# Shared experts of four token blocks run behind the last block's ranks, from features kept in memory

## Chip, cores and metric

One core of one Trainium2 chip runs the whole program in one launch. The metric is the device time of that launch in microseconds (us). TensorE (matrix products), VectorE, ScalarE and GpSimd run side by side, each in the order of its own instruction list; SP issues most transfers. They wait for one another through semaphores.

## The reference

The input x has 64 sequences of 64 tokens with 256 features, 4096 tokens in all. Two residual layers follow each other, and each is an attention and a mixture of experts:

```python
x = x + attn(cond_moe(x, cond_64))                 # 8 experts, top 2, two shared ones; 16 heads of 16
a = cond2(x, bias, mask, null_kv=cond_64)          # 16 heads of 64, one key and value, causal, layernorm
x = x + ffn(a)
# ffn: router of 64 experts in 8 groups, 4 groups kept, top 8, weights normalized times 2.5
scores = sigmoid(a @ router_w.T)
routed = sum over the 8 chosen e of w_e * relu2(a @ up_w[e]) @ down_w[e]        # 256 -> 128 -> 256
shared = relu2(a @ shared_up_w) @ shared_down_w                                 # 256 -> 512 -> 256
ffn = routed + shared                              # relu2(v) = max(v, 0)^2
```

The change touches when `shared` is computed for half of the tokens.

## The kernel before

Four phases follow each other: the first experts, the first attention, the second attention with the router and the shared experts of the last layer (`attention2`), and the routed experts (`slot_experts`). The tokens form 8 blocks of 512 (`NB`), a block has 4 tiles of 128. The residual stream of all tokens, `acc`, stays on chip.

The second attention is one list of steps m = 0 to 82, written out without a loop on every engine. A block has 8 steps, i = m % 8: steps 2t and 2t + 1 are the two halves (8 of 16 heads each) of tile t. For each half TensorE makes the scores (`scores`, two steps ahead), VectorE adds the bias and subtracts the maximum (`shift`), ScalarE takes the exponential, VectorE sums (`row_sums`), GpSimd normalizes (L1542), TensorE transposes (L1605) and multiplies with the values (L1614), ScalarE copies the result (`output`, L1804), and after both halves TensorE projects (L1625) and VectorE takes the tile's statistics (`projected`).

Into the same steps go the queries and keys of the next block (L1665 and others) and, one block late, the routing of block r by its age, the number of steps since block r ended (age = m - 8(r+1)):

- age 1 to 3: the attention's output is normalized to features z, transposed (L1676) and copied to `zT` by ScalarE (`z_features_0`, L1868) and VectorE (`z_features_1`, L2067);
- age 4: router logits (`logits`), ScalarE's exponential, VectorE's scores; ages 5 to 9: choice of groups and experts, weights, ranks (`ranks`, `take_ranks`), slots of all rows;
- ages 4, 5, 6, 6: the four up projections of the shared experts (`shared_up`, L1695), one of 128 hidden columns each, from `zT`; ScalarE takes relu and square (`square`, L1879 and L1881) into `h_`;
- ages 9 and 11: the two halves of the down projection (`shared_down`, L1719), each two tiles; VectorE adds them to `acc` at ages 10 and 12 (`add_shared`, L2128);
- ages 7 to 10: ScalarE stages each tile's features eightfold (`stage_z`, L1886); ages 9 to 11: VectorE stages the weights (`stage_weights`, L2199); ages 10 to 15: GpSimd sends the 32 pieces of a block's rows to their slots in memory (`send`, L1555), 6, 6, 5, 5, 5 and 5 a step.

Results that aren't the attention's own go through two PSUM banks in turn. `pieces` lists them by step; `place` gives each its bank and its count there, and TensorE waits in `opened` until the bank's last user has freed it:

```python
(("Z", r, 0), ("Z", r, 1), ("Q", nxt, 0, 1), ("D", b - 2, 1)),
(("L", r), ("U", r, 0)),
...
place[piece] = len(place) % 2, len(place) // 2 + 1
```

After step 63 only the routing of the last blocks is left: the tail. SP waits there for the statistics of the last tile, loads the 8 MB of expert up weights (L1496), and as soon as regions of `wide` come free the down weights: first `EARLY` = 30 experts where features, hidden values and the shared experts' weights stood (L1503, when all additions are done), then 16 where rows were staged (L1511). ScalarE loads the last 18 in the next phase. The next phase starts when every engine has reached the end of this one.

## Time and profile before

| | us |
|---|---|
| median of 3 runs | 1971.69 |
| lowest and highest | 1963.74, 1972.11 |
| the profiled execution's own time | 1962.36 |
| its span, first to last instruction | 1960.6 |
| second attention, first to last normalizing | 611.0 to 1185.4 |
| expert phase's first read | 1313.55 |

| engine | busy us | share of the span |
|---|---|---|
| TensorE | 1487.3 | 76% |
| VectorE | 1139.8 | 58% |
| GpSimd | 985.4 | 50% |
| ScalarE | 757.0 | 39% |

The shares are means over four phases with different limits, so they don't say what the change is worth: it acts on the second attention alone, and there differently on its steps and on its tail. TensorE's mean granted clock is 0.888 of full.

### The profile page before, as it was taken

The numbers are of one execution on the slowest core, as the hardware profiler recorded it, in microseconds if no ns is written. First come the engines' busy times: TensorE is split into PE (matmuls) and PEld (weight loads), VectorE is DVE, ScalarE is ACT, GpSimd is POOL, SyncE is SP. The second block draws the span as 40 slices with busy tenths as digits, with TensorE's granted clock in tenths as the row PEclk, the third lists the DMA queues.
The fourth block names the chain that finished last, engine by engine and source line by source line (L and its number), as shares of the span: only waits on it lengthen the run. The fifth ranks groups of instructions, "written<-read, shape, count | busy, mean of one in ns | idle before, by whom it ended". The sixth has DMA issues, their size and how long they took to land. (4 is left out here: it accounts for less than half of the span.)

```text
span 1960.6 us, 35193 instructions
## 1 busy us (share of the span) xinstructions
PE 1487.3 (76%) x11884; PEld 1178.8 (60%) x11885; DVE 1139.8 (58%) x2699; ACT 757.0 (39%) x1346; POOL 985.4 (50%) x922
## 2 busy tenths in 40 slices
PE   6867885778887998988988987207887866776773
PEld 4667783555554776766766764106776766666662
DVE  6545553898765477767777787402333544454445
ACT  3323331444533555646556444203333333332331
POOL 4654455656641114464555646544555555455553
PEclk9879996989998998999999998658899888989887
DMA  9954443589740001121111115374444766666545
GB/s 300 290 183 146 131 133 105 171 229 316 222 120 23 1 2 47 42 74 47 55 55 50 70 49 213 121 234 137 135 149 140 222 203 203 208 209 197 187 145 174
DMA packets 193523, 281.23 MB, mean 143 GB/s; under 512 B 28515, under 2 KB 160240, under 8 KB 190582
## 3 DMA queue, kind: packets, MB, share of 16 engines
q1 hardware_dynamic: 145446, 155.12, 27.7%
q0 software_dynamic: 34560, 84.30, 12.1%
q10 hardware_dynamic: 13392, 40.11, 6.2%
q8 instruction: 82, 1.34, 0.3%
q14 instruction: 43, 0.35, 0.1%
HBM read 137.66 MB, written 152.25 MB: 148 GB/s over the span
## 5 line engine op out<-in xcount | busy, mean ns | idle before, releaser
L2395 POOL DMA_INDIRECT y_rows<-se_ys,se_yidx x320 | 325.3, 1017 | 312.2 <-issue 276.0
L1555 POOL DMA_INDIRECT x_slots<-wide,a_sidx x256 | 257.8, 1007 | 94.5 <-issue 71.2
L2424 PE MATMUL ps<-wide,se_hT 128*128 x640 | 184.8, 440 | 101.4 <-ACT se_hT L2475 92.8
L1542 POOL TENSOR_TENSOR flat<-flat,a_rs 128x512 f32<-128x512 f32 x64 | 70.1, 1095 | 280.8 <-DVE a_rs L2039 279.7
L2424 PEld LDWEIGHTS ps<-wide,se_hT 128*128 128x128 f32 x640 | 134.8, 222 | 125.4 <-issue 105.9
L2541 DVE SCALAR_TENSOR_TENSOR se_h<-ps,se_h 128x512 f32<-128x512 f32 x80 | 55.4, 692 | 209.2 <-ACT se_h L2479 194.1
L2455 PE MATMUL ps<-w_up,se_xsT 128*128 x1280 | 169.8, 289 | 5.9 <-issue 5.1
L2455 PEld LDWEIGHTS ps<-w_up,se_xsT 128*128 128x128 f32 x1280 | 159.9, 203 | 13.2 <-issue 12.7
L2436 PE MATMUL ps<-ident,se_xs 128*128 128x128 f32 x640 | 93.8, 295 | 62.2 <-DMA se_xs<-x_slots 60.8
L1665 PE MATMUL ps<-w_up 128*128 128x256 f32 x448 | 118.2, 414 | 29.4 <-ACT flat L1868 22.5
L2472 ACT COPY se_xsT<-ps 128x512 f32<-128x512 f32 x80 | 46.9, 587 | 218.9 <-PE ps L2436 114.8
L2436 PEld LDWEIGHTS ps<-ident,se_xs 128*128 128x128 f32 x640 | 85.2, 156 | 73.9 <-issue 64.1
L1625 PE MATMUL ps<-w_up,flat 128*128 128x256 f32 x512 | 117.0, 382 | 5.4 <-ACT flat L1804 3.6
L1665 PEld LDWEIGHTS ps<-w_up 128*128 128x128 f32 x448 | 88.1, 204 | 47.8 <-ACT flat L1868 23.6
L491 POOL DMA_INDIRECT y_rows<-wide,e_tail_i x80 | 79.9, 998 | 72.7 <-DVE wide L946 50.5
L2479 ACT ACTIVATE se_h<-ps 128x512 f32<-128x512 f32 x80 | 47.8, 598 | 166.9 <-remote 100.0
L1625 PEld LDWEIGHTS ps<-w_up,flat 128*128 128x128 f32 x512 | 96.5, 191 | 25.6 <-issue 8.9
L1029 POOL TENSOR_TENSOR flat<-flat,a_mx 128x1024 f32<-128x1024 f32 x32 | 60.9, 1903 | 100.8 <-DVE a_mx L1240 100.8
L2550 DVE TENSOR_SCALAR se_ys<-ps,se_tail 128x256 f32<-128x256 f32 x160 | 69.9, 478 | 64.8 <-PE ps L2424 51.5
L2444 PE MATMUL ps<-ident,se_h 128*128 128x128 f32 x320 | 52.7, 290 | 41.5 <-DVE se_h L2541 40.6
L2485 ACT ACTIVATE se_ys<-ps,se_tail 128x256 f32<-128x256 f32 x160 | 66.9, 471 | 43.7 <-PE ps L2424 37.3
L213 PE MATMUL ps<-wide 128*128 128x512 f32 x128 | 67.2, 654 | 18.5 <-DVE wide L951 9.4
(373 smaller groups left out, 3591.5 us busy)
## 6 DMA issues: line engine op xcount, KB each, us to landing
x_slots<-wide SPq DMA_DIRECT2D x50, 1032.0 KB, 13.6
se_xs<-x_slots SPq DMA_DIRECT2D x80, 516.0 KB
se_got<-y_rows ACTq DMA_DIRECT2D x56, 512.0 KB
wide<-x_slots SPq DMA_DIRECT2D x20, 516.0 KB
e_xr<-in_x SPq DMA_DIRECT2D x16, 512.0 KB
w_up<-in_up SPq DMA_DIRECT2D x8, 1024.0 KB
wide<-in_down SPq DMA_DIRECT2D x5, 1024.0 KB
y_rows<-se_ys,se_yidx POOLq DMA_INDIRECT x320
```

The lines of the kernel that those rows point to most:

```text
L213: last = pe.matmul(bank, w[:, c, m * P:(m + 1) * P], hT[:, c, :], start=(c == 0), stop=(c == C - 1))
L491: pool.indirect_dma_start(out=y1_rows[g // GPB], out_offset=bass.IndirectOffsetOnAxis(ap=tail_i[:, g % TR1, b:b + 1], axis=0), in_=ys[g % ...
L1542: pool.tensor_tensor(pn[:, m % 2].rearrange("p j h k -> p h j k"), sc[:, m % 2, :, :, 0:S], rs[:, m % 2].rearrange("p (h j) -> p h j", h=2 ...
L1555: pool.indirect_dma_start(out=x_slots, out_offset=bass.IndirectOffsetOnAxis(ap=sidx[:, r % 2, t, k_:k_ + 1], axis=0), in_=stage[:, t, k_, ...
L1625: last = pe.matmul(ps[:, 7, 0:D], oT[:, j, :], wo[:, j, :], start=(j == 0), stop=(j == J2 - 1))
L1665: last = pe.matmul(bank[:, a * 2 * P:(a + 1) * 2 * P], wq[:, c, (2 * jj + a) * P:(2 * jj + a + 1) * P], xT_[:, c, u * 2 * P:(u + 1) * 2 * ...
L2395: pool.indirect_dma_start(out=y_rows, out_offset=bass.IndirectOffsetOnAxis(ap=yidx[:, (w - 2) % TR, b:b + 1], axis=0), in_=ys[:, (w - 2) % ...
L2424: last = pe.matmul(y_bank(w, side)[:, (b % 2) * D:(b % 2 + 1) * D], hT[:, b, :], w_dn[:, bass.ds(e[b], 1), :].rearrange("p o n -> p (o n)" ...
L2436: last = pe.transpose(ps[:, b // 2, (b % 2 * C + c) * P:(b % 2 * C + c + 1) * P], xs[:, w % XR, b, c * P:(c + 1) * P], ident[:])
L2455: last = pe.matmul(z_bank[:, b * P:(b + 1) * P], xsT[:, (w - 1) % 2, b, c, :], w_up[:, bass.ds(e[b], 1), c, :].rearrange("p o m -> p (o m) ...
L2485: last = act.activation(ys[:, (w - 2) % TR, b, :], y_bank(w, 0)[:, b * D:(b + 1) * D], ACT.Copy, scale=tail[:, (w - 2) % TR, b, 1:2])
L2550: last = dve.tensor_scalar(ys[:, (w - 2) % TR, b, :], y_bank(w, 1)[:, (b - 2) * D:(b - 1) * D], tail[:, (w - 2) % TR, b, 1:2], None, ALU.mult)
```

## The change

For blocks 3 to 6 (`LATE`) the four up projections, squares, two down halves and additions leave the steps. In their place SP copies `zT` to memory (`z_late`, 512 KB a block) once both halves of it stand; the next block's `zT` is written only when that copy is out. After the last tile's statistics SP loads the four copies back, ahead of the up weights, into regions that held the output, the transposed and the normalized probabilities and the scores. Block 7's two down halves move from steps 73 and 75 to step 71, one ahead of its ranks and one behind. Behind all steps TensorE then runs, for each of the four blocks, four up projections and two down halves (`late_down`, over six banks that the attention has left); ScalarE squares them, the first eight between its `stage_z` of block 7; VectorE adds all ten halves behind its tables (`add_late`). The down weights that go where `h_` and the shared weights stand wait until then (`EARLY_PARTS`), behind SP's other loads. Some semaphores are merged into others.

```diff
+        EARLY_PARTS = ((0, 8), (16, 20), (28, 30), (8, 16), (20, 28))
...
+            LATE = (3, 4, 5, 6)
+            LATE_DOWN = (NB - 1, *LATE)
+            late_zT = [flat[:, lo_:lo_ + C * BT].rearrange("p (c t) -> p c t", c=C) for lo_ in (0, 4096, 5120, 6144)]
+            late_bank = (0, 1, 2, 3, 6, 7)
+            squared = [r for r in range(NB - 1) if r not in LATE] + list(LATE_DOWN)
...
             def present(piece):
+                if piece[0] == "U" and piece[1] in LATE or piece[0] == "D" and piece[1] in LATE_DOWN:
+                    return False
...
+            for r in LATE:
+                for i in range(SH2):
+                    place["U", r, i] = len(place) % 2, len(place) // 2 + 1
...
             def sync_program(sp):
...
+                for n, r in enumerate(LATE):
+                    for c in range(C):
+                        bank, count = place["Z", r, c]
+                        sp.wait_ge(freed[bank], count)
+                    sp.dma_start(z_late[n], zT.rearrange("p c t -> p (c t)")).then_inc(z_out, 16)
+                sp.wait_ge(z_out, len(LATE) * 16)
                 sp.wait_ge(tile_done, NT)
+                for n in range(len(LATE)):
+                    sp.dma_start(late_zT[n].rearrange("p c t -> p (c t)"), z_late[n]).then_inc(z_back, 16)
...
-                for e in range(0, EARLY, WCOLS):
-                    sp.dma_start(w_dn[:, e:min(e + WCOLS, EARLY)], down2[:, e:min(e + WCOLS, EARLY)]).then_inc(wd_in, 16)
+                for lo_, hi_ in EARLY_PARTS[:3]:
+                    sp.dma_start(w_dn[:, lo_:hi_], down2[:, lo_:hi_]).then_inc(wd_in, 16)
...
+                sp.wait_ge(late_ps, 2 * len(LATE_DOWN))
+                for lo_, hi_ in EARLY_PARTS[3:]:
+                    sp.dma_start(w_dn[:, lo_:hi_], down2[:, lo_:hi_]).then_inc(wd_in, 16)
...
+                def late_down(k):
+                    r, half = LATE_DOWN[k // 2], k % 2
+                    bank = ps[:, late_bank[k % len(late_bank)], :]
+                    pe.wait_ge(h_ready, (squared.index(r) + 1) * SH2)
+                    wait(pe, late_added, k - len(late_bank) + 1)
...
+                        if b == NB:
+                            late_down(0)
                         ranks(b - 1)
+                        if b == NB:
+                            late_down(1)
...
+                pe.wait_ge(tile_done, NT)
+                pe.wait_ge(z_back, len(LATE) * 16)
+                for n, r in enumerate(LATE):
+                    for i in range(SH2):
+                        shared_up(r, i, late_zT[n])
+                    for half in range(2):
+                        late_down(2 * (n + 1) + half)
...
                     elif age in (7, 8, 9, 10):
-                        stage_z(r, (7, 8, 9, 10).index(age))
+                        t = age - 7
+                        stage_z(r, t)
+                        if r == NB - 1:
+                            for late in late_squares[2 * t:2 * t + 2]:
+                                square(*late)
...
+                for k in range(2 * len(LATE_DOWN)):
+                    add_late(k)
```

## Rows read from the trace of the kernel before

**Rows 1.** Windows: start:end, length, each engine's busy us (instructions), granted clock, DMA share, GB/s.

```profile
658.45:724.25 65.80, 62.45 (x577) 46.10 (x576) 39.68 (x110) 36.55 (x74) 8.59 (x9) 0.97 0.01 1
...
961.53:1041.26 79.73, 71.81 (x611) 52.98 (x610) 58.99 (x156) 43.91 (x80) 41.03 (x41) 0.96 0.15 54
...
1005.12:1043.20 38.08, 36.55 (x311) 26.13 (x310) 26.14 (x81) 18.77 (x36) 20.48 (x21) 1.00 0.17 60
```

**Rows 2.** Timeline of GpSimd, normalizing: start, length, line, count [idle before, releaser].

```profile
1030.44 1.10 POOL L1542 TENSOR_TENSOR flat<-flat,a_rs 128x512 f32<-128x512 f32 x1 [0.17 <-issue]
...
1041.26 1.04 POOL L1542 TENSOR_TENSOR flat<-flat,a_rs 128x512 f32<-128x512 f32 x1 [3.24 <-DVE a_rs L2039]
```

**Rows 3.** Timeline, steps 6 and 7 of the same block (TensorE, GpSimd).

```profile
1033.01 1.98 PE L1695 MATMUL ps<-flat,wide 128*128 128x512 f32 x4 [1.11 <-ACT wide L1879]
...
1037.05 0.96 POOL L1555 DMA_INDIRECT x_slots<-wide,a_sidx  x1 [0.30 <-issue]
...
1038.28 0.60 PE L1605 MATMUL ps<-ident,flat 128*128 128x128 f32 x4
```

**Rows 4.** Timeline, steps 1 and 2 of the same block (TensorE, ScalarE).

```profile
977.49 1.99 PE L1665 MATMUL ps<-w_up 128*128 128x256 f32 x8
...
980.17 3.72 PE L1719 MATMUL ps<-wide 128*128 128x256 f32 x16 [0.25 <-ACT w_up L1850]
...
982.36 1.90 ACT L1886 COPY wide<-wide 128x2048 f32<-128x2048 f32 x1
...
986.80 0.67 ACT L1804 ACTIVATE flat<-ps,a_vnull 128x512 f32<-128x512 f32 x1
...
987.63 2.54 PE L1625 MATMUL ps<-w_up,flat 128*128 128x256 f32 x11
```

**Rows 5.** Timeline, step 3 and the start of step 4.

```profile
999.42 0.58 ACT L1868 COPY flat<-ps 128x512 f32<-128x512 f32 x1 [5.00 <-remote]
...
1000.06 3.78 PE L1665 MATMUL ps<-w_up 128*128 128x256 f32 x8 [5.49 <-ACT flat L1868]
1003.63 4.16 PE L1719 MATMUL ps<-wide 128*128 128x256 f32 x16
1007.63 0.60 PE L1605 MATMUL ps<-ident,flat 128*128 128x128 f32 x4
```

**Rows 6.** Timeline of the tail (VectorE, TensorE, GpSimd, SP's queue).

```profile
1201.86 0.18 DVE L2049 BATCH_NORM_AGGREGATE a_mvb<-a_bst 128x2 f32<-128x6 f32 x1
...
1210.37 4.97 PE L1719 MATMUL ps<-wide 128*128 128x256 f32 x16 [0.34 <-ACT flat L1868]
...
1247.13 0.29 DVE L2111 TENSOR_SCALAR a_sel<-flat 128x256 bf16<-128x256 f32 x1 [9.02 <-issue]
...
1249.41 9.37 PE L1719 MATMUL ps<-wide 128*128 128x256 f32 x32
...
1262.25 0.96 POOL L1555 DMA_INDIRECT x_slots<-wide,a_sidx  x1 [16.49 <-DVE wide L2199]
...
1313.55 0.25 SPq L2374 DMA_DIRECT2D se_be_row<-block_expert  x1
```

**Rows 7.** Windows of the tail, columns as in rows 1.

```profile
1226.00:1249.00 23.00, 0.82 (x4) 0.27 (x3) 2.87 (x17) 9.73 (x12) 15.19 (x16) 0.59 0.45 171
...
1262.00:1303.00 41.00, 0.00 (x0) 0.00 (x0) 7.59 (x12) 0.00 (x0) 31.29 (x32) 0.53 0.83 235
...
1307.00:1308.00 1.00, 0.00 (x0) 0.00 (x0) 0.00 (x0) 0.00 (x0) 0.00 (x0) 0.50 0.00 0
```

**Rows 8.** Groups by line, five blocks from 780 to 1180: busy us, mean ns | idle before.

```profile
L1881 ACT ACTIVATE wide<-wide 128x512 f32<-128x512 f32 x21 | 13.2, 630 | 0.7
L1879 ACT ACTIVATE wide<-ps 128x512 f32<-128x512 f32 x21 | 12.5, 597 | 26.1 <-PE ps L1695 26.1
...
L2128 DVE TENSOR_TENSOR acc<-ps,acc 128x512 f32<-128x512 f32 x10 | 6.6, 665 | 2.9 <-PE ps L1719 2.9
```

**Rows 9.** Transfers by line, whole run: count, KB each, us from issue to landing.

```profile
wide<-in_up2s SPq DMA_DIRECT2D x1, 512.0 KB, 3.1
```

More of the change, by code:

```diff
@@ L1228, in item @@
                         last.then_inc(item_out, 1)
+                st = Steps(dve, dve_step)
                 def add_bias(n):
@@ L1460, in attention2 @@
                         place[piece] = len(place) % 2, len(place) // 2 + 1
+            last_in_step = [max(count for at_, count in place.values() if at_ == bank) for bank in range(2)]
+            for r in LATE:
+                for i in range(SH2):
+                    place["U", r, i] = len(place) % 2, len(place) // 2 + 1
             def routed(m):
@@ L1500, in sync_program @@
                 for bank in range(2):
-                    sp.wait_ge(freed[bank], max(count for at_, count in place.values() if at_ == bank))
-                for e in range(0, EARLY, WCOLS):
-                    sp.dma_start(w_dn[:, e:min(e + WCOLS, EARLY)], down2[:, e:min(e + WCOLS, EARLY)]).then_inc(wd_in, 16)
+                    sp.wait_ge(freed[bank], last_in_step[bank])
+                for lo_, hi_ in EARLY_PARTS[:3]:
+                    sp.dma_start(w_dn[:, lo_:hi_], down2[:, lo_:hi_]).then_inc(wd_in, 16)
                 sp.wait_ge(tables, 1)
@@ L1688, in logits, with shared_up @@
                     last.then_inc(done, 1)
-                def shared_up(r, i):
-                    if not present(("U", r, i)):
+                def shared_up(r, i, rows=zT):
+                    if ("U", r, i) not in place or rows is zT and r in LATE:
                         return
@@ L1694, in shared_up @@
                     for c in range(C):
-                        last = pe.matmul(bank, w_su[:, i, c, :], zT[:, c, :], start=(c == 0), stop=(c == C - 1))
+                        last = pe.matmul(bank, w_su[:, i, c, :], rows[:, c, :], start=(c == 0), stop=(c == C - 1))
                     last.then_inc(done, 1)
+                def late_down(k):
[3 more added lines that the diff above has]
+                    wait(pe, late_added, k - len(late_bank) + 1)
+                    for a in range(2):
+                        t = 2 * half + a
+                        for i in range(SH2):
+                            last = pe.matmul(bank[:, a * D:(a + 1) * D], h_[:, i, t * P:(t + 1) * P],
+                                             w_sd[:, i, :], start=(i == 0), stop=(i == SH2 - 1))
+                    last.then_inc(late_ps, 1)
                 def ranks(r):
@@ L1769, in tensor_program @@
                         project(m // 2 - 1)
+                pe.wait_ge(tile_done, NT)
+                pe.wait_ge(z_back, len(LATE) * 16)
+                for n, r in enumerate(LATE):
+                    for i in range(SH2):
+                        shared_up(r, i, late_zT[n])
+                    for half in range(2):
+                        late_down(2 * (n + 1) + half)
             def act_constants(act):
@@ L1875, in exp_logits @@
                                    scale=-1.0).then_inc(done, 1)
+                late_squares = [(r, i) for r in LATE for i in range(SH2)]
                 def square(r, i):
@@ L1897, in route @@
                         exp_logits(r)
-                        square(r, 0)
-                    elif age == 5:
+                        if r not in LATE:
+                            square(r, 0)
+                    elif age == 5 and r not in LATE:
                         square(r, 1)
-                    elif age == 6:
+                    elif age == 6 and r not in LATE:
                         square(r, 2)
@@ L1940, in scalar_program @@
                         normalized(b + 2, 0)
+                for late in late_squares[2 * TPB:]:
+                    square(*late)
             def dve_constants(dve):
@@ L2122, in weigh, with add_late @@
                                               ALU.mult))
+                def add_late(k):
+                    r, half = LATE_DOWN[k // 2], k % 2
+                    dve.wait_ge(late_ps, k + 1)
+                    a_ = acc[:, r * TPB + 2 * half:r * TPB + 2 * half + 2, :].rearrange("p t d -> p (t d)")
+                    dve.tensor_tensor(a_, ps[:, late_bank[k % len(late_bank)], :], a_, ALU.add).then_inc(late_added, 1)
                 def add_shared(r, half):
+                    if r in LATE_DOWN:
+                        return
                     bank, count = place["D", r, half]
```

41 lines of the change are left out of this document (21 added, 20 removed).

## The prediction

> **What bounds the kernel now.** I read the windows by stage first, then the timeline of one block and of the tail, then the groups by line. In the windows the reader should see that a block of 512 tokens whose predecessor is being routed takes 79.7 us, against 65.8 us for the one in which nothing is sent yet, and that TensorE is busy 71.8 of the 79.7 us, VectorE 59.0, GpSimd 41.0 [rows 1]. Then GpSimd's normalising of the probabilities, which opens every half tile: from the first of the eight steps to the first of the next block, at 1041.26, it is those 79.7 us, and where it is early TensorE is what the step waits for: step 7's is started at 1030.44, over by 1031.5, and TensorE transposes it only at 1038.28 [rows 2, 3]. So TensorE sets most steps, but not all. In step 2 the output projection starts at 987.63, just as ScalarE's copy of the attention output ends (986.80 + 0.67 us), and that copy is late because ScalarE staged rows for 1.90 us at 982.36, not because of TensorE [rows 4]. In step 3 ScalarE waits 5.0 us for a result of TensorE that the matmul rows show finished by then; after it TensorE runs at the granted clock of the lower level, 1.2 GHz (a 3.78 us group that takes 1.99 elsewhere) [rows 4, 5].
>
> The second place is the tail behind the last attention tile, of 111.7 us: from its last statistics (1201.86) to the first read of the expert stage (1313.55) [rows 6]. A chain on VectorE sets it up to 1262.25, when GpSimd can send block 7's first rows; then 32 sends of 1.27 us follow, to about 1303, and no byte moves after 1307, and some 7 us of barrier remain [rows 6, 7]. From 1262 to 1303 TensorE and ScalarE do nothing at all [rows 7]. Within that chain VectorE waits 9.02 us in one place for its own previous instruction [rows 6]; in the 23 us from 1226 it is busy 2.9 [rows 7]. No row says why.
>
> **The change part by part.** *Removed from the steps.* For blocks 3 to 6: four up projections, two down projections, eight ScalarE squares, two VectorE additions each. An up projection is 1.98 us with its drain, 1.8 from start to start [rows 3], a down half 3.7 to 4.2 [rows 4, 5], a square 0.60 + 0.63, an addition 0.67 [rows 8]. TensorE loses 4 x 1.9 + 2 x 3.8 = 15 us a block. What that is worth, by step:
> - Step 1, the first down half (3.72 us): nothing. ScalarE's order of table load, stage copy and output copy isn't touched, so the projection of step 2 still starts at about 987.5 [rows 4].
> - Step 3, the second down half: it runs 1003.63 to 1007.79, and step 4's transposes follow at 1007.63 [rows 5]: 3.8 us.
> - Steps 4 to 6, the up projections: 1.8 + 1.8 + (2 x 1.8 + 1.11 of waiting for a square) = 8.3 us [rows 3].
>
> Together 12.1 us of TensorE. Two others now come first. VectorE is busy 26.1 of the 38.1 us that follow 1005.12 [rows 1], and six waits make 10.4 of the rest; a hand-over of 0.7 us from ScalarE's exponential in each of four steps and 0.5 for the logits remain, so it can gain 7.1 + 0.7 (the addition) = 7.8. GpSimd works in order: five sends of 1.27 and a normalising of 1.2 are 7.6 us a step, and with step 4 earlier by 1.4 us the next block's normalising can't start before about 1034, against 1041.26: 7.3 [rows 2, 3]. So 7.3 us a block. Block 4's steps still hold a down half of block 2 (up projections alone go): 4.9 by the same working. Sum over the four blocks 4.9 + 3 x 7.3 = **27 us off**. The bounds: 0, if ScalarE and VectorE set the steps; 4 x 12 = 48, if the 5 us wait of step 3 goes too.
>
> *Added in the steps.* Four copies of the features to memory (512 KB each). A load of 512 KB lands in 3.1 us [rows 9]; the next block's features come 70 us later, so ScalarE's and VectorE's wait for the copy costs nothing, unless the queue were held for 70 us. SP, which issues them, has no other work in that stretch but its wait for the last tile. The merged semaphores at the start wait for the same loads: nothing.
>
> *The tail.* Block 6's second down half goes from ahead of block 7's logits; it is 5.0 us there (16 matmuls behind the transposes), so logits and VectorE's scores come some 4 us earlier: **-4**, or 0 if VectorE's unexplained waits absorb it. The four loads of features back (2 MB) go ahead of 8 MB of expert weights in SP's queue; those weights have 80 us to spare. Block 7's down half ahead of the ranks needs ScalarE's last square (about 1239) and 4.7 us [rows 6], over before the selection is there at 1247.42: nothing; if VectorE's waits vanished it would delay the ranks by 2 to 3 us.
>
> Behind the ranks stands the new chain. It starts when block 7's other half ends, near 1249.4 + 4.7 = 1254 [rows 6]. A late block is 4 x 1.9 of up projection, 1.25 until its last square, 2 x 3.62 of down: 16.1 us; four are 64.4. Two stage copies of 2.1 us stand between ScalarE's squares ahead of down projections, of which 1 us each reaches TensorE: 66.4, until 1320.5. The last addition (0.7) and 7 us of barrier give 1328.2 against 1313.55: +14.7. VectorE ends its routing some 8 us after the first send, so its additions are in time for the third block's result, which needs a bank back. Less the 4 us above, plus 3 us for one late result like step 3's: **+13 us**. The sends end at 1303 as before and are now covered. The 2 MB of down weights that wait for the last result need some 6 us at the rate of the tail's loads, and land within addition and barrier; SP's other loads stand ahead of them. The bounds of the tail: -4 (all freed work hides under the sends and 7 us of barrier: the chain would have to take under 49 us), and +60, if the chain ran at 1.2 GHz throughout (1.9 times as long on TensorE, by the 3.78 against 1.99 us [rows 4, 5]).
>
> Sum: -27 + 13 = **-14 us** on the profiled execution's 1962.4 (span 1960.6 and 1.8 around it): 1948. That execution lies 9.3 us below the median of the runs shown and 1.4 below the lowest; I add half of the distance and forecast **1953 us**.
>
> **The skill against the rows.** TensorE's matmul rows fill 90% of a block, its weight loads 53.0 of 79.7 us, 66% [rows 1]. The Trainium skill ("Perfetto Trace Analysis", Identifying the Most-Contended Engine) says that matmul busy time is a poor measure of how near TensorE is to its limit and wants the weight loads' share instead. By that rule TensorE has a third of the block free, taking matmuls away shortens nothing, and the sum would be the tail alone: the second rival below. The rows of step 7 (ready at 1031.5, taken up at 1038.28) speak for TensorE's order as the limit, those of step 2 against it.
>
> **The rivals.**
> 1. *Forecast*: four blocks some 5 to 8 us shorter, tail some 13 longer; net -22 to -5. 0.45.
> 2. *The steps don't shorten*: ScalarE, VectorE and GpSimd's order take over everywhere as in step 2. For it: 59 us of VectorE in 79.7 and the waits of 0.7 between it and ScalarE; against it the 10.4 us of VectorE's own waiting on TensorE. Gain 0 to 10, tail +13: net +3 to +13, with the 5 us above 1970 to 1980. 0.22.
> 3. *Slower*: the late chain on TensorE runs slow. It is a chain of up, square, down with one engine waiting for another, while GpSimd sends without pause; in 1226 to 1249, also during sends, TensorE's and VectorE's results came up to 9 us late and the clock stood mostly at 1.2 GHz [rows 6, 7]. Break-even is a chain of 66 + 14 = 80 us; two late results of 9 us reach it, half of the chain at the lower clock gives +30: net +5 to +25. 0.12. The Trainium skill ("TensorE: Matmul & The Clock Gate", What's actually happening) has the throttled clock as the default that activity lifts; the clock of the idle tail, 0.53 from 1262, agrees [rows 7]; by it a chain that keeps TensorE occupied recovers the full clock.
> 4. *More than forecast*: step 3's 5 us wait goes with TensorE's load, or the 20 us of unexplained waits in the tail: -25 to -40. 0.21. For it: block 1, without sends and down halves, has no such wait; against it, nothing in the change touches sends.
>
> **How the numbers follow.** About 0.5% (10 us) is what a measurement of this kernel can tell from no change. Of case 1, 0.32 lies beyond -10 and 0.13 within; case 2: 0.12 within, 0.10 slower; case 3: 0.10 slower, 0.02 within; case 4: 0.20 faster, 0.01 within. Faster 0.52, same 0.28, slower 0.20. The likeliest case's own range is 1940 to 1965. The range reaches over most of case 4 (-37 us on the own time, 1926) and of cases 2 and 3 (1980).
>
> **What would show it.** After: the block in which block 4 is routed should go from 79.7 to about 72 us with steps 4 to 7 shorter and steps 0 to 3 as now; TensorE busy about 57 of 72. The gap between TensorE's end and normalising in step 7 nearly closed. In the tail, TensorE busy from about 46 us to 118 us behind the last statistics, the last late addition about 119, the expert stage's first read at about 125 (now 111.7). I am wrong if step 7 keeps its start, if a late block takes over 20 us, or if the first read waits for the 2 MB of weights.

## The result: 1.4% slower, and the profile after

The changed kernel takes 1993.56 us in the median of 10 runs (1978.47 to 2007.48), the kernel before 1963.32 us beside it (10 runs, 1952.79 to 1978.26): a ratio of 1.0142, 95% interval 1.0100 to 1.0184. The forecast was 1953 us and a gain; the time lies above its range. The profiled execution is one of those that are timed, and in experiments 2, 5 and 13 below it is the slowest of them.

The profiled executions differ by 30.8 us of span (1960.6 before, 1991.4 after). I cut both at the same events. The work up to the first normalising is 3.7 us shorter, the 63 gaps between normalisings are 575.4 us long (574.3 before, forecast 27 less), from the last normalising to the last statistics it is 16.5 us in both, from there to the first read of the expert stage 136.3 us (111.7 before, forecast 124.7), and the expert stage takes 8.9 us more. So the steps gave nothing and the tail cost 24.6 us. The 63 gaps vary from profile to profile: with the steps of the kernel before they are 574.3 us, and 575.3, 574.6 and 565.2 in experiments 4, 5 and 13, which edit only the tail; with the steps of the changed kernel 575.4, and 571.1, 575.2 and 570.9 in experiments 1 to 3 (2 without the copies). So a few us in one profile say nothing, and the two groups don't differ.

First the windows of the three blocks in which blocks 3, 4 and 5 are routed (start:end, length, busy us of TensorE, weight loads, VectorE, ScalarE, GpSimd, granted clock, DMA share, GB/s); the second answers to the second window of [rows 1].

```profile
879.32:955.83 76.51, 66.07 (x595) 51.22 (x594) 59.06 (x155) 40.84 (x72) 41.28 (x40) 0.93 0.17 62
955.83:1037.21 81.38, 65.61 (x558) 47.69 (x557) 58.56 (x153) 37.37 (x71) 41.74 (x41) 0.88 0.17 61
1037.21:1112.95 75.74, 65.33 (x565) 49.05 (x564) 58.74 (x153) 40.98 (x73) 42.33 (x40) 0.88 0.17 63
```

TensorE is busy 65.6 us where it was 71.8: 53 matmuls fewer in the rows, but 6 us, not the 15 of the forecast, and the granted clock is 0.88 where it was 0.96. The block is 1.7 us longer. Where that lies is seen in the normalisings of GpSimd, the second group of [rows 2] being the next block's first:

```profile
955.83 1.05 POOL L1567 TENSOR_TENSOR flat<-flat,a_rs 128x512 f32<-128x512 f32 x1
968.67 1.10 POOL L1567 TENSOR_TENSOR flat<-flat,a_rs 128x512 f32<-128x512 f32 x1 [5.55 <-DVE a_rs L2096]
978.97 1.38 POOL L1567 TENSOR_TENSOR flat<-flat,a_rs 128x512 f32<-128x512 f32 x1 [9.20 <-DVE a_rs L2096]
988.30 1.38 POOL L1567 TENSOR_TENSOR flat<-flat,a_rs 128x512 f32<-128x512 f32 x1 [7.95 <-DVE a_rs L2096]
997.80 1.05 POOL L1567 TENSOR_TENSOR flat<-flat,a_rs 128x512 f32<-128x512 f32 x1
```

The gaps between such rows, in us, for this block in four kernels (gap n goes from step n's normalising to the next one; the last two kernels are experiments 6 and 7; gap 4 holds step 3's wait and down half of [rows 5]):

| gap | 0 | 1 | 2 | 3 | 4 | 5 | 6 | 7 | block |
|---|---|---|---|---|---|---|---|---|---|
| before | 7.7 | 10.3 | 8.4 | 8.8 | 13.7 | 12.2 | 7.8 | 10.8 | 79.7 |
| after | 12.8 | 10.3 | 9.3 | 9.5 | 9.9 | 12.5 | 7.7 | 9.4 | 81.4 |
| before, sends spread | 7.7 | 10.4 | 8.0 | 7.2 | 9.1 | 11.8 | 7.6 | 9.6 | 71.5 |
| after, sends spread | 7.9 | 10.3 | 7.8 | 7.0 | 9.5 | 12.6 | 6.4 | 6.7 | 68.2 |

Gap 4 lost 3.8 us, the down half that was taken out. Gap 7 lost 1.4 here (2.3 in the next block). Gap 0 gained 5.1, in the blocks after it 3.0 and 4.2. Its rows in the timeline of the changed kernel, and those of step 3, which answer to the first of [rows 5]:

```profile
956.80 4.73 PE L1690 MATMUL ps<-w_up 128*128 128x256 f32 x13 [0.34 <-issue]
...
958.48 0.49 DVE L2200 COPY flat<-ps 128x320 f32<-128x320 f32 x1 [4.18 <-remote]
959.94 0.60 ACT L1896 ACTIVATE w_up<-ps 128x512 f32<-128x512 f32 x1 [4.20 <-PE ps L1690]
...
964.28 0.60 ACT L1896 ACTIVATE w_up<-ps 128x512 f32<-128x512 f32 x1 [3.75 <-remote]
...
998.76 0.59 ACT L1916 COPY flat<-ps 128x512 f32<-128x512 f32 x1 [4.36 <-remote]
998.82 0.69 DVE L2126 COPY flat<-ps 128x512 f32<-128x512 f32 x1 [3.82 <-remote]
```

"Remote" marks a wait that ends on a signal which reaches the engine when no other engine's row ends; in the waits read here the result's own rows had ended some us earlier, and I call such a result late. The kernel before had one such place in each block, with a wait of 5.0 us in step 3. It is still there (4.4 and 3.8), and a second one has come at the turn of the block: VectorE waits 4.18 us for the ranks, whose matmuls ended at 955.6, and ScalarE 3.75 us for queries whose matmuls ended at 961.5, so each result came nearly 3 us late.

The tail, in the timeline (VectorE, TensorE, ScalarE, GpSimd, SP's queue); the first, second, fifth and last row answer to the first, third, fifth and last of [rows 6]:

```profile
1199.21 0.18 DVE L2106 BATCH_NORM_AGGREGATE a_mvb<-a_bst 128x2 f32<-128x6 f32 x1
...
1235.18 0.29 DVE L2170 TENSOR_SCALAR a_sel<-flat 128x256 bf16<-128x256 f32 x1 [7.51 <-remote]
...
1242.24 1.88 PE L1720 MATMUL ps<-flat,wide 128*128 128x512 f32 x4
...
1248.11 0.60 ACT L1929 ACTIVATE wide<-ps 128x512 f32<-128x512 f32 x1 [23.93 <-remote]
...
1258.76 1.28 POOL L1580 DMA_INDIRECT x_slots<-wide,a_sidx  x1 [15.38 <-DVE wide L2266]
...
1298.83 0.96 POOL L1580 DMA_INDIRECT x_slots<-wide,a_sidx  x1 [0.30 <-issue]
...
1304.20 0.69 DVE L2187 TENSOR_TENSOR acc<-ps,acc 128x512 f32<-128x512 f32 x1 [23.84 <-remote]
1304.26 0.60 ACT L1929 ACTIVATE wide<-ps 128x512 f32<-128x512 f32 x1 [30.33 <-remote]
1304.91 5.34 PE L1720 MATMUL ps<-flat,wide 128*128 128x512 f32 x8 [18.63 <-ACT wide L1929]
...
1318.82 0.69 DVE L2187 TENSOR_TENSOR acc<-ps,acc 128x512 f32<-128x512 f32 x1 [2.76 <-PE ps L1731]
...
1334.21 0.69 DVE L2187 TENSOR_TENSOR acc<-ps,acc 128x512 f32<-128x512 f32 x1 [2.76 <-PE ps L1731]
...
1335.46 0.25 SPq L2443 DMA_DIRECT2D se_be_row<-block_expert  x1
```

Block 7's 32 sends run from 1258.76 to 1299.8 without a pause. ScalarE, VectorE and TensorE stand still together until 1304.2 and go on together, right behind the last of them (the last packet of these sends ends at 1302.9 in the trace). The results that they wait for had been there for long: the down half whose addition starts at 1304.20 is over by 1282.9, the up projections squared from 1304.26 on by 1286.3. The late shared experts, from here on the chain, start late too: the first up projection is over by 1244.1, and ScalarE has it at 1248.11, behind block 6's sends; the rest of its wait of 23.93 us is for block 7's ranks, which stand ahead of that matmul. Undisturbed, a late block takes 15.4 us (from one last addition, 1318.82, to the next, 1334.21). In the windows (columns as above) the stretch looks like that of [rows 7] from 1226, VectorE at nothing:

```profile
1285.00:1304.00 19.00, 1.28 (x3) 0.21 (x2) 0.00 (x0) 0.00 (x0) 11.44 (x12) 0.66 0.76 214
1304.00:1334.00 30.00, 26.39 (x88) 17.11 (x88) 2.77 (x4) 9.72 (x16) 0.00 (x0) 0.93 0.00 1
```

### The profile page after: what moved, and what is told of

Read it like the earlier page. It is cut to its first block and busy times, and to the rows that moved or that the text cites. A ratio compares the mean times of both kernels' runs of the same rounds, so it can differ in the third digit from the quotient of the medians.

```text
span 1991.4 us, 35206 instructions
## 1 busy us (share of the span) xinstructions
PE 1519.2 (76%) x11884; PEld 1194.9 (60%) x11885; DVE 1139.0 (57%) x2699; ACT 758.1 (38%) x1346; POOL 987.1 (50%) x922
## 3 DMA queue, kind: packets, MB, share of 16 engines
q0 software_dynamic: 34560, 84.30, 11.9%
## 5 line engine op out<-in xcount | busy, mean ns | idle before, releaser
L1580 POOL DMA_INDIRECT x_slots<-wide,a_sidx x256 | 259.6, 1014 | 93.4 <-issue 71.8
L1690 PE MATMUL ps<-w_up 128*128 128x256 f32 x448 | 127.7, 439 | 29.2 <-issue 20.4
L1650 PE MATMUL ps<-w_up,flat 128*128 128x256 f32 x512 | 130.3, 411 | 12.1 <-ACT flat L1850 10.6
L1650 PEld LDWEIGHTS ps<-w_up,flat 128*128 128x128 f32 x512 | 104.5, 208 | 34.5 <-ACT flat L1850 13.0
L1690 PEld LDWEIGHTS ps<-w_up 128*128 128x128 f32 x448 | 94.0, 218 | 49.9 <-issue 24.4
L2505 PEld LDWEIGHTS ps<-ident,se_xs 128*128 128x128 f32 x640 | 86.3, 157 | 24.6 <-issue 14.2
L2554 ACT ACTIVATE se_ys<-ps,se_tail 128x256 f32<-128x256 f32 x160 | 67.1, 472 | 46.9 <-PE ps L2493 40.9
L1720 PE MATMUL ps<-flat,wide 128*128 128x512 f32 x128 | 65.7, 657 | 24.0 <-ACT wide L1929 18.9
## 6 DMA issues: line engine op xcount, KB each, us to landing
x_slots<-wide SPq DMA_DIRECT2D x50, 1032.0 KB, 13.7
```

Of the source, the lines that this page charges most:

```text
L1580: pool.indirect_dma_start(out=x_slots, out_offset=bass.IndirectOffsetOnAxis(ap=sidx[:, r % 2, t, k_:k_ + 1], axis=0), in_=stage[:, t, k_, ...
L1650: last = pe.matmul(ps[:, 7, 0:D], oT[:, j, :], wo[:, j, :], start=(j == 0), stop=(j == J2 - 1))
L1690: last = pe.matmul(bank[:, a * 2 * P:(a + 1) * 2 * P], wq[:, c, (2 * jj + a) * P:(2 * jj + a + 1) * P], xT_[:, c, u * 2 * P:(u + 1) * 2 * ...
L2505: last = pe.transpose(ps[:, b // 2, (b % 2 * C + c) * P:(b % 2 * C + c + 1) * P], xs[:, w % XR, b, c * P:(c + 1) * P], ident[:])
```

## The experiments

The theory: GpSimd's run of sends (indirect transfers, 1.27 us each) makes results of other engines come late, in the steps and in the tail; the change moved work into such runs and moved, not removed, the waits. The main rivals: TensorE's clock, the copies of the features, the weight loads. Ratios are against the kernel before, run beside each; its median was 1974, 1968, 1971 and 1940 us in the four groups of runs (1 to 4, 5 to 8, 9 to 12, 13 to 15), so only ratios are compared between groups. The expert stage, which no edit touches, took 631 to 665 us from its first matmul in the profiles, so I compare these up to its first read: "the steps" are the 63 gaps (574.3 us before, 575.4 after), "selection" (VectorE's choice of block 7's experts, `a_sel`) and "first read" (of the expert stage) are us behind the last normalising (61.8 and 128.2 before, 52.5 and 152.8 after).

**1. The steps alone.** Left out: the shared experts of blocks 3 to 6.

```diff
-                for n, r in enumerate(LATE):
-                    for i in range(SH2):
-                        shared_up(r, i, late_zT[n])
-                    for half in range(2):
-                        late_down(2 * (n + 1) + half)
...
-                late_squares = [(r, i) for r in LATE for i in range(SH2)]
+                late_squares = []
...
-                for k in range(2 * len(LATE_DOWN)):
+                for k in range(2):
                     add_late(k)
```

> The changed kernel without its late chain: the shared experts of blocks 3 to 6 are left out altogether (their features are still copied out and read back; block 7's stays). It prices the chain and shows the steps alone. Theory: the steps gained nothing and the whole loss is the tail, so the time falls by the 24 us that the tail grew by, to that of the kernel before (ratio 0.995 to 1.005), the 64th normalising stays at about 1183 us and the first read of the expert stage comes about 112 us behind the last statistics. Rival, my forecast: the steps do shorten by 27 us when the profile is taken again (the one profile of the changed kernel fell into slow steps): ratio about 0.985.

Ratio 0.9963 (0.9924 to 1.0002), steps 571.1, first read 128.4. The chain is the whole loss in the tail (152.8 - 128.4 = 24.4 us), and with four blocks' shared experts not computed at all the steps are 3 us shorter than the kernel before's, less than profiles of the same steps differ. My forecast of 27 is refuted.

**2. Without the copies too.** Left out as well: the features' way to memory and back.

```diff
-                    sp.dma_start(z_late[n], zT.rearrange("p c t -> p (c t)")).then_inc(z_out, 16)
...
-                    sp.dma_start(late_zT[n].rearrange("p c t -> p (c t)"), z_late[n]).then_inc(z_back, 16)
...
-                        act.wait_ge(z_out, (LATE.index(r - 1) + 1) * 16)
...
-                        dve.wait_ge(z_out, (LATE.index(r - 1) + 1) * 16)
```

> As the run before, and the four copies of features to memory, the waits for them and the loads back are left out too. If the copies (2 MB out of the steps, at the moment when the next block's features are due) took the gain, the four blocks shorten by up to 27 us against the run before and the ratio to the kernel before falls to 0.985 or less. Theory: the copies cost nothing that shows, the blocks stay at 75 to 81 us, and only the reads back leave the start of the expert stage: 0 to 4 us less than the run before.

Ratio 0.9897 (0.9817 to 0.9976), steps 575.2, first read 128.6. Blocks of 76.5, 83.1, 74.1 and 69.5 us: the copies are not what ate the gain. The lower ratio has an interval that overlaps the one of run 1, and no part of the profile up to the first read is shorter.

**3 and 4. Pauses in the tail's sends.** GpSimd waits behind each tile for its landing; run 3 in the changed kernel for blocks 6 and 7, run 4 in the kernel before for block 6 (`r == NB - 2`).

```diff
                             in_=stage[:, t, k_, :], in_offset=None).then_inc(sent[t], 16)
+                        if r >= NB - 2 and k_ == K2 - 1:
+                            pool.wait_ge(sent[t], (r + 1) * 16 * K2)
```

> The changed kernel, with GpSimd waiting behind each tile's eight sends of blocks 6 and 7 until they have landed. Theory: results of TensorE and VectorE come late while GpSimd issues sends without a pause; with pauses the two stretches without progress (1220 to 1248 and 1285 to 1304 us) go, block 7's ranks come some 10 us earlier and the late chain ends some 20 us earlier: 15 to 30 us off the changed kernel, ratio 0.99 to 1.005 to the kernel before. Rival: the stretches are due to something else (weight loads, the clock): they stay, and the waits for landing add 2 to 3 us to each of eight tiles of sends, which the chain hides: 0 to 10 us more than the changed kernel.

> The kernel before, with the same pauses in block 6's sends alone. Theory: VectorE's stretch from 1226 to 1249 us (busy 2.9 of 23) goes, the ranks and with them the first send of block 7 come 10 to 16 us earlier, ratio 0.992 to 0.995. Rival: the stretch stays; the pauses lie before the ranks and cost nothing: ratio 1.000, or up to 1.005 if they delay block 6's last send past block 7's first.

Run 3: ratio 1.0044 (0.9986 to 1.0102), first read 143.8, 9 us earlier than unpaced. Its late chain goes through without a stop (timeline, VectorE's last two additions, TensorE between them, GpSimd's last pause, first read):

```profile
1287.83 0.69 DVE L2189 TENSOR_TENSOR acc<-ps,acc 128x512 f32<-128x512 f32 x1 [2.76 <-issue]
...
1296.01 7.17 PE L1733 MATMUL ps<-wide 128*128 128x256 f32 x32 [1.35 <-ACT wide L1933]
...
1303.22 0.69 DVE L2189 TENSOR_TENSOR acc<-ps,acc 128x512 f32<-128x512 f32 x1 [2.77 <-PE ps L1733]
1303.60 0.96 POOL L1580 DMA_INDIRECT x_slots<-wide,a_sidx  x1 [1.96 <-DMA x_slots<-wide,a_sidx]
...
1322.33 0.25 SPq L2445 DMA_DIRECT2D se_be_row<-block_expert  x1
```

The chain ended at 1303.9, 18 us ahead of the first read: now the paused sends set the end, which is why 9 us came of it and not 20.

Run 4: ratio 0.9990 (0.9943 to 1.0037). The selection comes at 39.4 us instead of 61.8. The same work on VectorE, from the reciprocal behind the router's exponential to the selection, in its timeline; the first row is the kernel before's reciprocal, whose selection is at 1247.13 [rows 6]:

```profile
1220.36 1.75 DVE L2073 RECIPROCAL wide<-wide 128x256 f32<-128x256 f32 x1
...
1221.07 1.75 DVE L2075 RECIPROCAL wide<-wide 128x256 f32<-128x256 f32 x1
...
1229.02 0.29 DVE L2113 TENSOR_SCALAR a_sel<-flat 128x256 bf16<-128x256 f32 x1
```

It took 26.8 us before and takes 8.0 now. The same stretch as in the first of [rows 7], 23 us up to block 7's ranks, in its windows:

```profile
1206.50:1229.50 23.00, 15.33 (x57) 10.14 (x58) 19.24 (x62) 13.01 (x20) 11.75 (x12) 0.85 1.00 384
```

VectorE is busy 19.24 of 23 us, in [rows 7] 2.87, with more bytes moved (384 against 171 GB/s). So the stretch without progress is the unbroken sends' doing, and the amount of traffic is not. The first read gained only 5.2 us (123.0): with the pauses block 6's last sends end where block 7's begin.

A word on these pauses. The Trainium skill ("Perfetto Trace Analysis", DMA Instruction — SWDGE (GPSIMD)) has the row of such a transfer end with its descriptors written, not with its data moved. The trace agrees: behind each eight sends, of 0.96 to 1.4 us busy each, run 3 waits another 2 to 10.7 us for their landing.

**5. Weights later.** In the kernel before, the up weights wait for block 6's sends.

```diff
+                sp.wait_ge(sent[TPB - 1], (NB - 1) * 16 * K2)
                 for e in range(0, E2, WCOLS):
                     sp.dma_start(w_up[:, e:e + WCOLS], up2[:, e:e + WCOLS]).then_inc(w_res, 16)
```

> The kernel before, with the 8 MB of up weights loaded only when block 6's last rows have landed. Two causes remain for VectorE's 23 us without progress beside block 6's sends: the sends alone, or the weights that are loaded beside them (which make each send land later). If the weights: the stretch goes, block 7's selection comes 20 to 25 us behind the last statistics (45 in the kernel before), its sends start behind block 6's last one and end 10 to 16 us earlier, ratio 0.992 to 0.995. If the sends alone: selection stays at about 45 us and the ratio at 1.000; should the weights be late for the expert stage then, the first read or the first matmuls of that stage come later and the ratio is up to 1.01.

Selection at 65.6 us, with a wait of 9.61 ahead of it: the stretch stays without any weight load beside it (28.8 us from the reciprocal to the selection). The ratio of 0.9933 (0.9884 to 0.9982) is below 1; the profile, with the first read at 132.5, shows no place for a gain, and I leave it unexplained.

**6 and 7. Spread sends**, in the kernel before and in the changed one.

```diff
-                SENT_UP_TO = (0, 6, 12, 17, 22, 27, TPB * K2)
+                SENT_UP_TO = (0, 4, 8, 12, 16, 20, 24, 28, TPB * K2)
```

> The kernel before, with four rows of sends in each of eight steps, where it has six or five in each of six. Theory: the results that come 5 us late once in a block (the gap from step 4's normalising to step 5's, 13.9 us) come of the run of sends; spread, the run is broken by idle time of GpSimd in each step, and that gap falls to 9 or 10 us: blocks of 73 to 75 us where they are 78 to 80, 20 to 25 us in all, ratio about 0.988. Rival: the late result has to do with what TensorE and ScalarE do in that step; the gap stays at 13 to 14 us and the blocks at 78 to 80: ratio 1.000.

> The same spreading in the changed kernel. Theory: the late stretch, which in the changed kernel lies in the block's first step (gaps of 10.7 to 12.8 us there, 7.7 in the kernel before), goes as well; with the down half and the up projections away the blocks fall to 71 to 73 us where they are 70 to 81, and the steps show for the first time what was taken from TensorE: 5 us a block less than the kernel before with the same spreading. Rival, the clock: TensorE falls to 1.2 GHz more often with less work, whatever the sends do; the blocks stay at 75 to 81 us and the granted clock at 0.88.

Run 6: ratio 0.9835 (0.9789 to 0.9882). One line of GpSimd's schedule takes 44.6 us out of the steps (529.7). Windows of the block in which block 4 is routed:

```profile
946.10:1017.61 71.51, 68.52 (x611) 51.29 (x610) 59.20 (x156) 44.01 (x80) 42.08 (x41) 1.00 0.17 61
```

All of TensorE's 611 matmuls are there, the block is 8.2 us shorter than [rows 1] and the granted clock 1.00. Gap 4 fell from 13.7 to 9.1 with the down half still in it, and no wait like step 3's is left. Not all of the 8.2 us is a late result: 1.6 of them are gap 3, where in the kernel before GpSimd, in its own order, normalises right behind six sends without a pause (8.8 us, now 7.2). In the tail nothing was gained: selection 71.4, first read 136.7, and 27.4 us from the reciprocal to the selection; the last statistics come 24.9 us behind the last normalising, where they took 16.5.

Run 7: ratio 0.9884 (0.9838 to 0.9929). Its windows for the blocks in which blocks 3 to 6 are routed:

```profile
876.80:943.68 66.88, 62.35 (x598) 48.48 (x596) 59.17 (x155) 39.77 (x72) 42.40 (x40) 1.00 0.20 71
943.68:1011.87 68.19, 59.24 (x563) 45.07 (x563) 57.72 (x153) 39.58 (x72) 42.32 (x41) 0.95 0.20 71
1011.87:1080.07 68.20, 58.68 (x561) 44.71 (x560) 57.69 (x153) 38.84 (x72) 42.51 (x40) 0.95 0.20 71
1080.07:1141.88 61.81, 44.25 (x405) 32.25 (x404) 52.10 (x141) 28.22 (x46) 37.72 (x35) 0.82 0.20 70
```

With the late results gone, the change does shorten blocks: by 4.7, 3.3 and 3.3 us against run 6 (71.5 each), while the last one is 2.8 longer (59.05 there): 8.5 us in all, gained in gaps 6 and 7 (the up projections). Gap 4 gains nothing from the missing down half. The tail takes it back threefold: first read 161.9 against 136.7, with 22.5 us between two additions of the chain that are 12 apart undisturbed.

**8. Filler for the clock.** Eight small matmuls, overwritten at once, where TensorE waits for GpSimd, in the changed kernel.

```diff
-                    pe.wait_ge(p_ready, m + 1)
                     wait(pe, pT_sb, m)
+                    if m >= 4 * HB:
+                        for _ in range(8):
+                            pe.matmul(ps[:, 6, 0:P], before_b[:], ones_b[:], start=True, stop=True)
+                    pe.wait_ge(p_ready, m + 1)
```

> The changed kernel, with eight matmuls of 128 columns in bf16 whose result is overwritten (some 0.5 to 0.9 us of TensorE, an estimate from the 0.44 us of the four that make the ranks' sums) ahead of each half tile's transposes from block 4 on, where TensorE waits for GpSimd. If the lower clock is what ate the gain (0.88 to 0.93 granted in blocks 4 to 6 of the changed kernel, 0.96 in the kernel before), the granted clock rises towards 0.96 and the blocks shorten by 3 us or more each, 10 us in all. If it is not, they keep their length, or gain up to 0.9 us in each step in which TensorE came last.

Ratio 1.0203 (1.0166 to 1.0239). Windows of the three blocks shown of the changed kernel:

```profile
877.42:957.69 80.27, 70.54 (x650) 54.06 (x649) 60.12 (x155) 38.44 (x70) 41.27 (x40) 0.96 0.17 59
957.69:1039.35 81.66, 71.12 (x638) 54.34 (x638) 58.54 (x154) 39.69 (x74) 42.15 (x40) 0.88 0.17 61
1039.35:1113.36 74.01, 63.90 (x611) 48.20 (x610) 59.47 (x153) 37.80 (x69) 42.45 (x41) 0.93 0.18 64
```

The first has the clock of the kernel before (0.96) and is 3.8 us longer than without filler; the third, at 0.93 for 0.88, is 1.7 shorter. The three together are 2.3 us longer. Runs 6 and 7 say it more plainly: with the sends spread, full work runs at 1.00 and reduced work at 0.95, and the reduced blocks are the shorter ones. The clock is not what ate the gain.

**9 to 12. Both remedies.** Spread sends and pauses in block 6: run 9 the kernel before, run 10 the changed kernel (pauses in block 7 too), run 11 the changed kernel with two late blocks and one pause in block 7, run 12 as run 9 with run 5's weights. Run 11's edit, without the line of runs 6 and 7:

```diff
-            LATE = (3, 4, 5, 6)
+            LATE = (3, 4)
...
+                        if (r == NB - 2 or r == NB - 1 and t == 1) and k_ == K2 - 1:
+                            pool.wait_ge(sent[t], (r + 1) * 16 * K2)
```

> The kernel before with both remedies: four rows of sends in each of eight steps, and in the tail GpSimd waiting behind each tile of block 6's sends for their landing. The spread sends gave 44.6 us in the steps but left 71.5 us from the last normalising to block 7's selection; the pauses alone brought that to 39.4 us and the first read of the expert stage to 123 us behind the last normalising (128.2 in the kernel before, 136.7 with the spreading alone). If the two add up, the first read comes 12 to 14 us earlier than with the spreading alone, ratio 0.975 to 0.979. If block 6's paused sends then end too late for block 7's, the gain is 0 to 6 us and the ratio 0.981 to 0.984.

> The changed kernel with both remedies, pauses in block 7's sends too, so that no stretch without progress is left in the steps or beside the late chain. This is the change by itself: in the steps 8 to 9 us less than the run before (blocks of 67 to 68 us for 71.5, the last one 2 to 3 us longer); the late chain of four blocks at 14 us each is over some 40 us behind block 7's last routing and before the paused sends end, so the first read comes 143 to 146 us behind the last normalising, as with the pauses alone, against 123. Net +10 to +13 us on the run before, ratio 0.981 to 0.985 to the kernel before. Rival: stretches without progress come of something else in the chain; the first read stays at 160 us and the ratio at 0.988.

> As the run before, but only blocks 3 and 4 are late, and block 7's sends have one pause, behind the second tile. If a chain that ends before the sends is free, the steps keep 8 us of gain (two blocks of 67 to 68 us, the others 71.5, the last one 59) and the tail is that of the first run of this call plus one pause of 2 to 10 us: 0 to 6 us less than that run, ratio 0.973 to 0.979. If the pause or the late loads cost more than the steps gain, it is slower than that run by 1 to 8 us.

> The first run of this call, with the 8 MB of up weights behind block 6's sends. The first two pauses were 6.8 and 6.0 us long and the later ones 2.2 to 2.6, and up weights were on their way during the first two; without them each should be 2 to 3 us, block 6's sends end 7 to 9 us earlier, and block 7's follow if its rows are staged by then: 4 to 8 us less than the first run, ratio 0.972 to 0.976. Rival: block 7's first rows are the limit, or the weights come too late for the expert stage: 0, or up to 10 us more.

| run | ratio (95%) | steps | selection | first read |
|---|---|---|---|---|
| 9 before, both | 0.9797 (0.9741 to 0.9854) | 528.4 | 49.4 | 131.2 |
| 10 after, both | 0.9825 (0.9762 to 0.9888) | 523.0 | 46.4 | 148.6 |
| 11 two late blocks | 0.9806 (0.9749 to 0.9862) | 525.9 | 54.0 | 141.6 |
| 12 run 9, later weights | 0.9843 (0.9787 to 0.9900) | 528.5 | 51.8 | 134.9 |

Run 9's pauses brought 5.5 of the 12 to 14 us expected of the tail, as much as the same pauses in run 4 (5.2). The expectation took run 4's first read, but the spreading itself keeps the statistics 25.0 us behind the last normalising (24.9 in run 6, 16.5 before), as the spread sends of block 5 reach behind it. Run 10 against run 9 is the change without stops: 5.4 us less in the steps (1.7 us more in an early block that no edit touches hides some), 17.4 more to the first read. The ratios' intervals overlap; in the one profile of each, the change costs 12 us net even so. Run 11's two late blocks saved 7.4 us in the steps, but the next block, where block 5's projections are computed in the steps again, took 75.6 us for 71.4, and the first read came 10.4 us later; why is not shown. Run 12's block 6 was sent 4 us faster (49.3 us for 53.5, from its first send to block 7's first), yet the first read stands 27.2 us behind the start of block 7's last tile of sends, 19.3 in run 9; the weights now move beside these sends, which is the likely cause, and not shown.

**13 to 15. What in a run of sends?** Run 13: GpSimd computes (four repeated normalisings) between the tiles of block 6 and doesn't wait for landings. Run 14 (sends spread): it waits for a tile only when four rows of the next are sent. Run 15 is run 9 with pauses in block 5 too. The edits of the three, run 13's shortened:

```diff
+                        if r == NB - 2 and k_ == K2 - 1:
+                            for i in range(4):
+                                pool.tensor_tensor(pn[:, 0]..., sc[:, 0]..., rs[:, 0]..., ALU.mult).then_inc(made, 1)
...
+                        if r == NB - 2 and k_ == 3 and t > 0:
+                            pool.wait_ge(sent[t - 1], (r + 1) * 16 * K2)
...
+                        if (r == NB - 2 or r == NB - 3 and t >= 2) and k_ == K2 - 1:
+                            pool.wait_ge(sent[t], (r + 1) * 16 * K2)
```

> The kernel before, with GpSimd repeating one normalising four times (1.05 us each, the result is not used) behind each tile of block 6's sends, where the fourth run let it wait for the landing. Sends then come at the same mean rate as there (16 in some 30 us), but GpSimd never idles. If the number of sends in a time is what makes results late, the stretch goes and block 7's selection comes about 40 us behind the last normalising (39.4 with the waits, 61.8 in the kernel before). If GpSimd must have waited for landings, the selection stays at 55 to 65 us.

> The kernel before with spread sends; in the tail GpSimd waits for a tile's landing only when it has sent four rows of the next tile, so that up to twelve sends are under way and it hardly idles. If the sends under way are what counts and twelve are few enough, the selection comes as early as with the full waits (49.4 us behind the last normalising) and block 6's sends end about 8 us earlier than there: ratio 0.975 to 0.979. If the run without idle time counts, the stretch is back: selection at about 71 us, ratio 0.983.

> The kernel with spread sends and pauses in block 6, with pauses also behind the third and fourth tile of block 5, whose sends lie just behind the last normalising. With the spreading the last statistics come 25 us behind the last normalising, in the kernel before 16.5. If sends of block 5 make the last tiles' results late, the statistics return to 16 to 18 us and the first read comes 5 to 8 us earlier: ratio 0.974 to 0.978. If not, only the pauses are added: 0 to 5 us more than without them. In each block before the last the same pauses fall into steps 5 and 7 of block 5's sends only; the steps keep their 71.5 us.

Run 13: ratio 0.9995 (0.9957 to 1.0033), selection 39.5 us, as with the waits (8.6 us from the reciprocal to the selection). Its windows from 14 us ahead of the ranks to 10 us behind them:

```profile
1204.00:1228.00 24.00, 19.59 (x78) 13.56 (x76) 19.03 (x67) 9.18 (x13) 19.26 (x20) 0.93 0.73 278
```

GpSimd is busy 19.26 of 24 us, VectorE 19.03: not a busy GpSimd but a dense run of sends makes results late. Run 14: ratio 0.9812 (0.9775 to 0.9848), selection 50.4, first read 122.9, and 8.0 us from the reciprocal to the selection, with block 6's tiles of sends 10.9 to 11.9 us apart (10.1 to 10.9 unpaced, 12.3 to 16.6 in run 9). A bound on the sends under way is thus enough and nearly free. Run 15: 0.9841 (0.9810 to 0.9871); the statistics return to 16.2 us as expected, but the first read comes at 135.9: the time went into pauses.

The lowest ratios are those of runs 9, 11 and 14, and they can't be told apart; run 14 has the earliest first read of all. Runs 9 and 14 beat the kernel before by some 2% and the changed one by more, without late blocks.

## Why the prediction was wrong

- *The steps, -27 us: failed (got +1).* Gap 4 lost 3.8 us as forecast for the down half of step 3; of the other 3.5 us gaps 5 to 7 gave 1.2 here and 2.1 in the next block. The failing step is "so 7.3 us a block": it let GpSimd and VectorE alone come next. Late results at the turn of each block took it back (3.0 to 5.1 us in gap 0), and step 5 (gap 5: 12.2 before, 12.5 after) kept its length, as VectorE set it: its rows follow each other without a pause from the router's scores at 1009.76 to the sums at 1019.14. Late results are not all of the miss. With the sends spread the four stretches give 8.5 us, not 27: there the missing down half is worth nothing (gap 4: 9.1 with it, 9.5 without), so the 3.8 us were right only beside the late result. The bound of GpSimd, "about 1034", is also some 2 us late by its own terms (from 1010.44 less 1.4, three steps of 7.6 us end at 1031.8); VectorE's 7.8 would have stood in its place. The forecast saw step 3's 5.0 us wait [rows 5] and treated it as part of that step; runs 6 and 7 show that it belongs to the sends. Its own sign that it was wrong is there: step 7 starts 72.0 us into the block, 68.9 before.
- *TensorE sets most steps: held in part.* In run 6 it is busy 68.5 of 71.5 us; run 7 takes 6 to 10 us of that away and gains 3 to 5 a block.
- *Rival 2 (steps don't shorten)* had the outcome of the steps, not the cause: no other engine's order took over everywhere. The Trainium skill's rule ("Perfetto Trace Analysis", Identifying the Most-Contended Engine), of whose two measures the prediction took the weight loads' share, pointed to the same outcome; but this share is 72% in run 6 (51.29 of 71.51 us) and in run 7's first block (48.48 of 66.88), and with fewer matmuls that block is shorter: the trace does not bear out the cause.
- *The tail, +13 us (got +24.6): the sign was right, the late result mis-sized.* TensorE began the chain 43.0 us behind the last statistics (1242.24; forecast 52.1, or 48 with the 4 us of earlier logits), and an undisturbed late block takes 15.4 us (16.1). "3 us for one late result" was 18.6 (TensorE's wait at 1304.91) and some 12 us more of smaller waits and slower stretches, 4.4 of them a wait behind the first up projection. Against that the 7 us of barrier were 0.6: the first read stands 0.6 us behind the last addition. From its first matmul to its last addition the chain took 92.7 us for 67.1; barrier 6.4 less, start 9.1 less: 10 us over the chain's own sum of +14.7. That the tail came no further off is in part luck: errors of 25.6, 9.1 and 6.4 us had opposite signs.
- *Rival 3* named this mechanism, late results during sends, for the tail, with a chance of 0.12 and +5 to +25 us. It was right for the tail; it did not see the steps, and the measured +30.8 us of span lies above its range.
- *The copies at nothing: right* (runs 1 and 2). *The reads: wrong at the end:* the 2 MB of weights that wait for the last result put 3.6 us more between the first read and the first matmul (7.7 us for 4.1; 4.2 and 4.3 in runs 1 and 3, where they go earlier). The other 5.3 of the expert stage's 8.9 us lie within what that stage varies between profiles.
- *Block 7's selection 4 us earlier:* it was 9.3 us earlier behind the last statistics (36.0 for 45.3), and worth nothing: block 7's first send came only 0.8 us earlier (59.6 for 60.4, by late results in between), and the chain's second half had to wait for the last of these sends.

## What to carry to other kernels

A wait on a result that its engine's rows show finished is no property of the step where it stands: look what runs beside it, and remove that first; here taking work from the step only moved the wait. Work that is moved to a "free" stretch should be priced by what the engines achieved in that stretch before; here VectorE's 2.9 busy us of 23 beside the sends were the price tag. Before relieving the busiest engine, try breaking up long runs of transfers from GpSimd: here one line of schedule took 44.6 us out of the steps, more than the whole change was meant to bring (14).

## What was not expected of the hardware

Beside a dense run of indirect sends from GpSimd (1.27 us each) results reach the other engines late, and they stand still for up to 19 us at a time (1285 to 1304); then all go on together when the last has landed (1302.9); four sends in each step of 7 to 12 us leave every block of full work at 71.3 to 71.5 us (runs 6, 9, 12, 14 and 15) and, in the block shown of run 6, a granted clock of 1.00; five or six in each of six steps give 76 to 80 us, and 0.96 in the block shown. In the tail it isn't GpSimd being busy (run 13), nor the weight loads (run 5). Why the results are held is not shown; that up to twelve sends under way don't hold them in the tail is (run 14).
